# A bias of the gathered rows moved from VectorE to GpSimd, a weight's split spread, and one setup step moved six tiles later

## What was changed

The addition of b2 for the 20 source tiles and the 5 early batches is done by GpSimd, in place, on the gathered rows of x before VectorE reads them. The mixed tiles and the later batches keep VectorE's addition. The six parts of W4's split (ScalarE and VectorE) lie at windows 0, 1, 2, 4, 6 and 10 of the layer's start, where they lay at 0 to 5. The scales of the chain (VectorE) are made at window 8, where they were made at window 2.

```diff
+BIASED_BATCHES = 5
...
+        t.bias_by_pool = t.layer == 3 and not t.mixed and (not t.chain or t.batch < BIASED_BATCHES)
...
+    w4_split_at = {begin["3"] + k: c for c, k in enumerate((0, 1, 2, 4, 6, 10))}
...
+            def bias_x(t):
+                if t.bp == 0:
+                    pool.wait_ge(bias_loaded[2], 16)
+                pool.wait_ge(x_ready[t.x % 2], (t.x // 2 + 1) * 16)
+                rows = row_x[t.x % 2][:, :]
+                nc.gpsimd.tensor_tensor(rows, rows, bias_bc[2][:, :], ALU.add).then_inc(x_biased, 1)
...
             def window(w):
+                biased = 0
+                rows = [t for t in due(w + 2) if t.bias_by_pool]
                 for t in due(w + 3):
+                    while biased < len(rows) and t.layer == 3 and rows[biased].x <= t.x - 2:
+                        bias_x(rows[biased])
+                        biased += 1
                     load(t)
+                for t in rows[biased:]:
+                    bias_x(t)
...
-                for layer, first in ((2, TURNED + 6), (3, W3_SPLIT), (4, begin["3"])):
+                for layer, first in ((2, TURNED + 6), (3, W3_SPLIT)):
...
+                if w in w4_split_at:
+                    split_w(4, w4_split_at[w])
...
-                dve.wait_ge(x_ready[t.x % 2], (t.x // 2 + 1) * 16)
+                if t.bias_by_pool:
+                    dve.wait_ge(x_biased, t.bp + 1)
+                else:
+                    dve.wait_ge(x_ready[t.x % 2], (t.x // 2 + 1) * 16)
...
-                if t.x == 0:
-                    dve.wait_ge(bias_loaded[2], 16)
-                V.tensor_tensor(to[:, :], to[:, :], bias_bc[2][:, :], ALU.add).then_inc(x1_ready, 1)
+                if t.bias_by_pool:
+                    dve.sem_inc(x1_ready, 1)
+                else:
+                    V.tensor_tensor(to[:, :], to[:, :], bias_bc[2][:, :], ALU.add).then_inc(x1_ready, 1)
...
+                if w in w4_split_at:
+                    low_w(4, w4_split_at[w])
...
-                if w == begin["3"] + 2:
+                if w == begin["3"] + 8:
                     chain_scales()
```

More of the change, by code:

```diff
@@ L129, in number_tiles @@
 def number_tiles(seq, preps, first_source):
-    n = dict.fromkeys(("pn", "ln", "top", "k", "li", "x", "c", "r", "hn", "hr", "er", "rr", "an"), 0)
+    n = dict.fromkeys(("pn", "ln", "top", "k", "li", "x", "c", "r", "hn", "hr", "er", "rr", "an", "bp"), 0)
     per = {}
@@ L163, in number_tiles @@
         t.x1_before = per.get(("x1", t.zs), 0)
+        t.bias_by_pool = t.layer == 3 and not t.mixed and (not t.chain or t.batch < BIASED_BATCHES)
+        if t.bias_by_pool:
+            t.bp = number(t, "bp")
         if t.layer == 3:
@@ L452, in build @@
         x1_ready = sem("x1_ready")
+        x_biased = sem("x_biased")
         x1_stored = [sem(f"x1_stored{s}") for s in range(2)]
@@ L1768, in _ @@
                 for layer, top_from, each, low_from in ((2, 22, 1, TURNED + 6), (3, W3_AT + 3, 2, W3_SPLIT),
-                                                        (4, W4_AT + 3, 2, begin["3"])):
+                                                        (4, W4_AT + 3, 2, None)):
                     if top_from <= w < top_from + each * KC and (w - top_from) % each == 0:
@@ L1777, in _ @@
                             grow4()
-                    if low_from <= w < low_from + KC:
+                    if low_from and low_from <= w < low_from + KC:
                         low_w(layer, w - low_from)
+                if w in w4_split_at:
+                    low_w(4, w4_split_at[w])
                 if w == RANKED:
```

## The computation

```python
h = jnp.maximum(_layernorm(x), 0.0)
x = x + gat(relu(gat(h, W1, att1, b1)), W2, att2, b2)     # layers 1 and 2
h = jnp.maximum(_layernorm(x), 0.0)
x = x + gcn(relu(gcn(h, W3, b3)), W4, b4)                 # layers 3 and 4
# gat(h):  softmax over a node's incoming edges, weights times (h @ W)[src], summed, + b
# gcn(h):  sum over src of dinv[src] * dinv[dst] * (h @ W)[src], + b
```

## Baseline

| | before |
|---|---|
| time, median of 3 | 2142.08 us |
| the profiled execution's own time | 2137.7 us |
| its span in the trace | 2135.9 us |
| TensorE busy | 2097.4 us (98%) |
| VectorE busy | 1409.3 us (66%) |
| ScalarE busy | 917.1 us (43%) |
| GpSimd busy | 906.5 us (42%) |
| share of TensorE in the chain that ended last | 91% |
| granted TensorE clock, mean | 0.994 of full speed |

### Profiler output for the unedited kernel

The page is one execution under the profiler, slowest core; times in us unless marked ns, Lnnn a source line. Parts: engine busy times, 40 slices in busy tenths (PEclk is TensorE's granted clock), DMA queues, the critical chain, the costliest instruction groups (busy, mean ns, idle before and its releaser), DMA issues.

```text
span 2135.9 us, 35015 instructions
## 1 busy us (share of the span) xinstructions
PE 2097.4 (98%) x12965; PEld 1315.4 (62%) x12965; DVE 1409.3 (66%) x3210; ACT 917.1 (43%) x1289; POOL 906.5 (42%) x1106
## 2 busy tenths in 40 slices
PE   7999999999999999999999999999999999999997
PEld 4666666656666666666566666666666666666664
DVE  8989754334667679787877577466567547875552
ACT  4444454443454445443455444333344333333331
POOL 3212157724233221255544454443245632346662
PEclk9999999999999999999999999999999999999999
DMA  5988999995555659998787554466699636776552
GB/s 184 236 222 200 217 211 176 168 201 161 193 195 191 213 193 221 227 228 207 260 294 245 192 171 141 157 244 236 228 335 324 226 115 210 237 239 220 194 195 99
DMA packets 284688, 448.98 MB, mean 210 GB/s; under 512 B 180468, under 2 KB 180666, under 8 KB 284391
## 3 DMA queue, kind: packets, MB, share of 16 engines
q1 hardware_dynamic: 244150, 274.06, 47.2%
q0 software_dynamic: 40368, 172.69, 25.3%
HBM read 235.03 MB, written 179.98 MB: 194 GB/s over the span
## 4 chain that ended last, share of the span: by engine, by line
PE 91%; DVE 4%; DMA 2%; issue 2%; POOL 1%; ACT 1%; SPq 0%; POOLq 0%; DVEq 0%; ACTq 0%
PE ps_h L1134 70%; PE ps_h L1153 11%; PE ps_z L1095 5%; PE ps_e L1232 1%; PE ps_e L1233 1%; PE ps_e L1222 1%; PE ps_e L1223 1%; DVE bn L1319 1%; DMA row_x<-in_x,perm_x 1%; DVE pre L1341 0%; DMA edge_mem<-meta_rows 0%; DVE pre L1345 0%; PE ps_e L1175 0%; DVE z_lo L1385 0%; DMA row_in_wide<-rows,pos_agg 0%
## 5 line engine op out<-in xcount | busy, mean ns | idle before, releaser
L1134 PE MATMUL ps_h<-w_hi,x_keep 128*128 128x384 f16 x2376 | 488.3, 326 | 0.0
L1134 PE MATMUL ps_h<-w_hi,z_hi 128*128 128x384 f16 x1668 | 408.1, 326 | 0.4 <-DVE w_lo L1309 0.4
L1134 PE MATMUL ps_h<-w_lo,z_hi 128*128 128x384 f16 x1668 | 408.2, 326 | 0.0
L1134 PE MATMUL ps_h<-w_hi,z_lo 128*128 128x384 f16 x1668 | 407.8, 326 | 0.0
L1134 PEld LDWEIGHTS ps_h<-w_hi,x_keep 128*128 128x128 f16 x2376 | 231.4, 98 | 149.5
L952 ACT ACTIVATE row_wide<-ps_h,grow 128x768 f32<-128x768 f32 x159 | 142.9, 899 | 361.6 <-PE ps_h L1134 353.5
L1134 PE MATMUL ps_h<-w_lo,x_keep 128*128 128x384 f16 x1188 | 290.3, 326 | 0.0
L1385 DVE TENSOR_TENSOR z_lo<-ps_z,z_hi 128x768 f16<-128x768 f32 x139 | 132.6, 954 | 211.1 <-ACT z_hi L965 210.5
L767 POOL TENSOR_SCALAR veps<-mv 128x1 f32<-128x1 f32 x158 | 42.3, 268 | 448.1 <-DVE mv L1322 445.5
L1134 PEld LDWEIGHTS ps_h<-w_hi,z_lo 128*128 128x128 f16 x1668 | 163.4, 98 | 108.3 <-issue 0.7
L1134 PEld LDWEIGHTS ps_h<-w_lo,z_hi 128*128 128x128 f16 x1668 | 163.4, 98 | 108.3 <-issue 0.7
(11 more groups left out here) (262 smaller groups left out, 3624.2 us busy)
## 6 DMA issues: line engine op xcount, KB each, us to landing
rows<-row_wide SPq DMA_DIRECT2D x159, 384.0 KB
rows<-row_wide SPq DMA_DIRECT2D x40, 385.5 KB
row_in_wide<-in_x SPq DMA_DIRECT2D x40, 384.0 KB, 4.1
row_in_wide<-rows SPq DMA_DIRECT2D x40, 384.0 KB, 5.0
x_rows<-pre SPq DMA_DIRECT2D x40, 384.0 KB, 3.6
res<-x_rows SPq DMA_DIRECT2D x40, 384.0 KB, 4.3
pure_rows<-row_wide SPq DMA_DIRECT2D x39, 384.0 KB
row_in_wide<-pure_rows SPq DMA_DIRECT2D x39, 384.0 KB, 5.6
```

Source lines behind the costliest of these rows:

```text
L1134: last = nc.tensor.matmul(ps_h[s][:, a, 0:HALF], zp[:, c, :], wp[:, c, a * HALF:(a + 1) * HALF], start=(c == 0 and zp is zh and wp is hi), ...
```

## Measured

Slower: a run takes 1.5% more time than it did.

The kernel became slower: 2172.94 us as the median of 4 runs (2168.28 to 2177.89), against 2141.39 us before (4 runs); the ratio is 1.0149, 95% interval 1.0127 to 1.0171. The prediction was 2147 us, with a range up to 2154. The profiled execution took 2177.89 us, span 2176.1 us; it is one of the two longer ones (the other two took 2168.3 and 2168.6 us), so its difference of 40.2 us from the span before is some 9 us more than that of the medians. The causes are therefore read from stretches, not from the whole span.

A forecast was written before the change was run, and what follows sets the result against it. The prediction took TensorE to bound the kernel where the change acts. Added idle time at layer 3's start and regained idle time gave +9 - 4 = +5 us, so 2147 us, range 2138 to 2154.

The forecast's parts named there:

- at most 7.6 us can come back: TensorE's two idle stretches, 3.83 us of 40 and 3.73 us of 70, cap the gain, however much VectorE is relieved.
- VectorE loses 33.5 us of work, GpSimd gains 64 us: VectorE loses 35 additions of 0.958 us; GpSimd, busy for half of these stretches, gains 35 of about 1.82 us.
- VectorE's addition comes 5 to 8 us later: Start of layer 3: VectorE's addition waits behind GpSimd's in-order queue; TensorE goes on near 1053, idling 8 to 10 us more.
- the +9 us of the sum: Start of layer 3: the added TensorE idle time, estimated at 8 to 10 us, of which later tiles give nothing back.
- Most of the second stretch's idle time comes back: Second TensorE idle stretch, 3.73 us of 70, where VectorE runs late: most returns; with the z_lo wait, 5 to 6 us.
- -4 us: The gain entered in the sum, for the z_lo wait and most of the second stretch's idle time.
- The 3.04 us wait for z_lo: TensorE's wait for z_lo, which the chain's scales hold back on VectorE, was counted among what can be gained: 3.04 us.
- The strongest way to the other side: GpSimd's half-idle time absorbs the additions, the boundary doesn't slip, most of 7.6 us returns: 2136 us; faster by over 0.2%: 0.17.

## Afterwards

### Why the prediction was right in direction and wrong in size

The main cause is the addition on GpSimd, and it costs in two ways. With the addition put back on VectorE alone, the rest of the change kept, the kernel took 2141.7 us in place of 2172.9.

The first way is a ring of waits. For each tile GpSimd issues the next gather, adds b2 (1.82 us), waits for VectorE's addition and statistics (2.62 us), makes the factors of the norm, and only then comes to the next tile, while VectorE waits for GpSimd's addition. One turn took 10.9 to 13.5 us at the start of layer 3, where other gathers stand in the same queue, and 7.5 and 6.9 us behind it; TensorE's tile takes about 6.5 us. With the addition replaced by counters written by GpSimd for the same 1.8 us, which VectorE still had to wait for, the kernel took 2159.7 us: about 19 us. The second way is that GpSimd's addition reads the on-chip memory while VectorE works. It makes out the rest, 12 us by the medians and 7 us in the stretch of the profiled executions (29.8 us against 23.0 us with the counters). Additions of other data for which nobody waited cost 29 us (2168.7 us); counters for which nobody waited, of the same 1.5 us, cost nothing measurable against the addition put back (2141.8 us).

- TensorE bounds the kernel, and at most 7.6 us can come back. This held: its idle time in the two stretches where it idles (1020 to 1060 and 1100 to 1170 us) was 7.6 us before, and no kernel here beat the one before.
- VectorE loses 33.5 us of work, GpSimd gains 64 us. The sizes held (35 additions of 1.819 us), but the prediction took VectorE's loss of work for a relief. The additions of the 20 source tiles were 19.2 us on VectorE; from 990 to 1205 us its idle time before the first addition of these tiles, 7.1 us before the change, became 39.1 us:

```profile
L1366 DVE TENSOR_TENSOR pre<-row_in_wide,row_x 128x768 f32<-128x768 f32 x20 | 19.1, 956 | 39.1 <-POOL row_x L811 23.2 <-issue 15.5 <-DMA row_in_wide<-rows 0.2
```

- At the start of layer 3 VectorE's addition comes 5 to 8 us later, with 8 to 10 us more idle time of TensorE, which goes on near 1053 us. The delay, the point at which TensorE goes on and the +9 us of the sum held; the idle time by itself did not. In the profiled execution TensorE was 4.7 us late before it came to layer 3, mostly through a wait at 848 us, when nothing of the change had run. Counted from there, VectorE's addition (1027.0 us before, 1039.1 us after) came 7.3 us later, TensorE (1044.3 us before, 1058.2 us after) went on at what would be 1053.5 us, and the first sums of layer 2's edges on TensorE, work that both kernels pass in the same order, came 9.5 us later. That +9 fits the 9.5 us is partly luck: only 5.7 us are more idle time (9.6 us in three waits, 3.8 us before). The rest goes with the clock, which the sum left out: behind two of the three waits TensorE ran at the lower of its two levels (granted clock 0.67 on the mean from 1040 to 1050 us; six transposes took 1.54 us in place of 0.82), behind one before. With the first six tiles put back on VectorE, the start lost 1.1 us.
- Most of the second stretch's idle time comes back; with the wait for z_lo this was put at 5 to 6 us of gain, and taken into the sum as -4 us. This is the step that failed. In the windows with edges, where VectorE runs late, its relief of 0.96 us a tile was to win; 20.3 us were lost there, and 20.6 us in the kernel with the first six tiles put back too. One part is the ring, which the prediction saw at the start of the layer alone. Another is that VectorE is kept out, a cost that the prediction put at nothing without a reason. After the change, VectorE, then GpSimd, at two places of that stretch:

```profile
1079.80 1.65 DVE L1503 TENSOR_TENSOR score<-edge_mem 128x1 f32<-128x1 f32 x1
...
1087.15 2.55 DVE L1520 TENSOR_TENSOR e_max<-e_top,lrelu 128x1 f32<-128x1 f32 x1
```

```profile
1079.60 1.81 POOL L811 TENSOR_TENSOR row_x<-row_x,bias_bc 128x768 f32<-128x768 f32 x1
...
1087.86 1.81 POOL L811 TENSOR_TENSOR row_x<-row_x,bias_bc 128x768 f32<-128x768 f32 x1
```

Each of the two instructions of one column (0.14 and 0.16 us as a rule) ends just as GpSimd's addition ends: 1081.45 and 1081.41, 1089.70 and 1089.67. The second has its start 0.71 us ahead of GpSimd's recorded start; what held it in that time is not shown. The Trainium skill's SBUF — State Buffer, under "Who interferes with whom", says that a VectorE instruction with two inputs in SBUF contends with a GpSimd instruction that reads SBUF, not with one that only writes it. The runs agree on both sides: 2.21 us in place of 0.95 us beside GpSimd's addition, 0.95 us and at most 1.02 us beside its counters.

The trace before the change already showed it. GpSimd's other bias addition, from which the prediction took its 1.82 us, stood beside the same kind of instruction there, which ended 0.02 us behind it, VectorE first:

```profile
1207.84 0.72 DVE L1494 TENSOR_TENSOR e_max<-e_top,lrelu 128x1 f32<-128x1 f32 x1
```

```profile
1206.74 1.80 POOL L808 TENSOR_TENSOR x_keep<-x_keep,bias_bc 128x768 f32<-128x768 f32 x1
```

- The 3.04 us wait for z_lo, which the chain's scales hold back, goes. It went at its place but didn't come back as time: with the moves of the scales and of the split alone the kernel took 2141.7 us, and TensorE waited 3.94 us for z one tile later. With the addition on GpSimd and without these moves the kernel took 2161.6 us. In the profiled executions the moves saved 3.5 us at the start of the layer and cost 8.9 us in the windows with edges, where they now fall; how much of this is the same as the cost of the reading was not tried.
- The strongest way to the other side, that GpSimd's half-idle time absorbs the additions, is refuted for the addition (2172.9 us) but holds for mere time in its queue that nobody waits for (2141.8 us). The busy share was no guide: what mattered was what the instruction read, and who stood behind it.

What stays open: the split between ring and reading is by a kernel in which the addition is replaced, not by taking VectorE's lock-out away alone, and its counters too held up one instruction of VectorE, four times by 0.8 to 1.1 us. The two ways needn't add up, as 29 us for the additions without the wait shows (there VectorE also kept its own additions). In the profiled execution, 4.9 us were lost ahead of layer 3, most of them at 848 us, and 5.4 us at 1911.6 us, where a wait for z_lo took 4.77 us in place of 2.09 us. They are about the 9 us by which two of the change's four executions are longer, but only one execution was profiled, and neither was followed.

### What to carry to other kernels

Before an elementwise operation with two inputs is moved from VectorE to GpSimd, count three things, not the busy shares: its own time there (1.82 us for 0.96 us here), the time for which it keeps out VectorE's instructions with two inputs in the on-chip memory, however small they are (up to 2.55 us for one of 0.16 us here), and the ring that arises when GpSimd also does a later step of the same tile. A queue that is idle for half of the time can still be in a ring that is longer than the bound engine's tile (6.9 us and more against 6.5 us here). Look too whether the engine already runs such an operation: its neighbours in the trace may show the price. To price such a move, replace the operation once by one that only takes time and once by one that nobody waits for: the two runs tell apart what the whole change mixes.

### What the runs showed of the hardware

While GpSimd added 768 columns of f32 (1.82 us, or 1.47 us of other data), VectorE's instructions with two inputs in the on-chip memory were held when they came within the addition: those of one column ended 0.01 to 0.03 us behind GpSimd's end, and took up to 2.55 us in place of 0.16 us; additions of 768 columns ended 0.82 us behind it, and took up to 2.97 us in place of 0.95 us (the latter with additions for which nobody waited). Instructions of VectorE with one such input were not touched beside GpSimd's additions: a subtraction of 768 columns whose other input is TensorE's output (z_lo from ps_z) took 0.96 us as elsewhere, and the statistics of 384 columns at most 0.56 us. It works the other way too: GpSimd's three instructions for the factors, 0.19, 0.56 and 0.26 us alone, took 0.84, 1.29 and 0.67 us while VectorE made the attention scores from two inputs. GpSimd's writing of counters left VectorE's instructions with two inputs alone (0.95 us, at most 1.02 us, for 768 columns). But it held up one with a single input, a TENSOR_SCALAR of 128x128 f32: 0.29 us alone, it took up to 1.38 us and ended 0.08 us behind a counter's end.
